# Edge counts of a graph network packed two to a PSUM word and evicted as 16-bit pairs by one engine

### What does this kernel compute?

```python
def _sage_conv(x, src, dst, W_l, b_l, W_r):
    agg = segment_sum(x[src], dst, num_segments=N_NODES)
    cnt = segment_sum(ones_like(dst), dst, num_segments=N_NODES)
    mean = agg / jnp.maximum(cnt, 1.0)[:, None]
    out = mean @ W_l.T + b_l + x @ W_r.T
    ...
for _ in range(STEPS):
    t = jnp.einsum('nd,kod->kno', h, W_et) + b_et[:, None, :]
    msg = t[etypes, src]
    a = segment_sum(msg, dst, num_segments=n_nodes)
    h = _gru_cell(a, h, W_ih, b_ih, W_hh, b_hh)
```

### What was edited?

Before, a node's matmul had 125 columns: a one-hot over 4 types x 25 tiles, and one over 25 tiles. Now it has 63. The one-hot over the tile is multiplied by weights that depend on the type, 1 for types 0 and 2 and 256 for types 1 and 3, in two sets of 25 columns (types 0 and 1, types 2 and 3). Thirteen further columns hold the counts over all types, two tiles to a word. A PSUM value is then the sum of one count and 256 times another, and as a 16-bit integer it is two bytes, which the later matmuls read as fp8 values with a step of two bytes. A PSUM group is 8 nodes instead of 4, and there are two groups of buffers instead of four. ScalarE makes both evictions of each group; the second one goes straight to the place where the SAGE layers read it. The eight shifted copies are gone, and one gather of 64 slots takes the place of two of 32. Keys are transposed once, as one code, and taken apart afterwards in 16-bit integers.

```diff
-HQ = K * Q + Q
+QH = -(-Q // 2)
+HQ = 2 * Q + QH
+RG = 8
+NG = P // RG
...
-            copies = shifted.rearrange("(c n) r -> c (n r)", c=COPIES)
-            with sp.Fori(0, COPIES) as c:
-                sp.dma_start(copies[bass.ds(c, 1), :].rearrange("o (a b) -> (o a) b", a=P),
-                             keys_dram[bass.ds(c * STEP, NR * RUN)].rearrange("(a b) -> a b", a=P))\
-                  .then_inc(s["shifted_out"], 16)
...
-                sp.wait_ge(s["all_out"], (m + 1) * 24 - short * 6 if short else (m + 1) * 24)
-                sp.dma_start(wide[:, bass.ds(m * (Q * 2 * P), Q * 2 * P)],
-                             ublk[:, half].rearrange("p q h d -> p (q h d)")).then_inc(s["au_stored%d" % half], 16)
...
+            runs = keys_dram.rearrange("(r f) -> r f", f=STEP)
             for q in range(Q):
-                for half in range(2):
-                    pool.indirect_dma_start(sloti[:, q * SLOTS + half * RUN:q * SLOTS + (half + 1) * RUN], None,
-                                            shifted, bass.IndirectOffsetOnAxis(ap=row_at[:, half, q:q + 1], axis=0))\
-                        .then_inc(s["slots_in0" if q < 2 * FIRST else "slots_in"], 16)
+                pool.indirect_dma_start(sloti[:, q * SLOTS:(q + 1) * SLOTS], None,
+                                        runs, bass.IndirectOffsetOnAxis(ap=row_at[:, q:q + 1], axis=0))\
+                    .then_inc(s["slots_in0" if q < 2 * FIRST else "slots_in"], 16)
...
-            def build(it, first):
+            def build(it2, first=False, halves=(0, 1)):
                 for buf in range(2):
-                    pe.wait_ge(s["oh_ready"], it * 2 + (buf + 1))
-                    for g4 in range(4):
-                        g = buf * 4 + g4
+                    it = it2 * 2 + buf
+                    pe.wait_ge(s["oh_ready"], it + 1)
+                    for j in range(2):
                         if not first or buf:
-                            pe.wait_ge(s["typed_out"], it * 8 + (g - 3))
-                            if g4 < 3:
-                                pe.wait_ge(s["all_out"], it * 6 + (buf * 3 + g4 - 2))
-                        for h in range(2):
-                            for i in range(4):
-                                r = g4 * 4 + i
-                                ins = pe.matmul(B[:, 2 * g4 + h, i * HQ:(i + 1) * HQ],
+                            pe.wait_ge(s["evacuated"], it * 2 + (j - 1))
+                        for i in range(RG):
+                            r = j * RG + i
+                            for h in halves:
+                                ins = pe.matmul(B[:, 2 * j + h, i * HQ:(i + 1) * HQ],
                                                 oh_low[64 * h:64 * h + 64, buf, r // 2, :, r % 2],
                                                 oh_high[64 * h:64 * h + 64, buf, r // 2, :, r % 2],
                                                 start=True, stop=True)
                         ins.then_inc(s["ps_ready"], 1)
...
-                    edges = au[:, pairs, q, :] if z == SC else au[:, 2 * c, q, 0:FEW]
+                    edges = au[:, 4 * c:4 * c + 4, q // 2, :, q % 2] if z == SC else au[:, 4 * c, q // 2, 0:FEW, q % 2]
...
-                a4 = atile[i].bitcast(F8).rearrange("p (k q d) -> p k q d", k=K, q=Q)
+                a4 = atile[i].bitcast(F8).rearrange("p (t q d e) -> p t e q d", t=2, q=Q, e=2)
...
+            def move(m, half, g, halves=2):
+                act.wait_ge(s["ps_ready"], m * NG + (g + 1))
+                made = B[:, 2 * (g % 2):2 * (g % 2) + halves, 0:RG * HQ].rearrange("p h (i x) -> p h x i", i=RG)
+                typed = blk[:, half, 0:halves, :].rearrange("p h (x r) -> p h x r", r=P)
+                act.activation(typed[:, :, :, RG * g:RG * (g + 1)], made[:, :, 0:2 * Q, :], ACT.Copy)
+                act.activation(au16[:, bass.ds(m * 2, halves), :, RG * g:RG * (g + 1)], made[:, :, 2 * Q:HQ, :], ACT.Copy)\
+                   .then_inc(s["evacuated"], 1)
...
+            def slot_codes(m0, m1):
                 at = slice(m0 * P, m1 * P)
...
+                link(dve.tensor_tensor(unlike[:, at].rearrange("p (q j) -> p q j", j=SLOTS),
+                                       sloti[:, at].rearrange("p (q j) -> p q j", j=SLOTS),
+                                       node_key[:, 2 * m0:2 * m1].unsqueeze(2).to_broadcast([P, 2 * (m1 - m0), SLOTS]),
+                                       ALU.bitwise_xor))
+                dve.tensor_single_scalar(code[:, at], unlike[:, at], 32767.0, ALU.min).then_inc(s["codes_made"], 1)
+
+            def slot_parts(m0, m1, g):
                 at = slice(m0 * P, m1 * P)
                 dve.wait_ge(s["kt_copied"], g)
...
+                dve.tensor_single_scalar(tile16[:, at], slot16[:, at], -K * P, ALU.bitwise_and)
+                dve.tensor_single_scalar(lane16[:, at], slot16[:, at], K * (P - 1), ALU.bitwise_and)
...
+            def pair(m, its=4):
                 for u in range(2 * its):
                     at, buf = bass.ds(m * P + u * GR, GR), u % 2
...
+                    tiles = oh_tile[:, buf]
+                    dve.tensor_tensor(tiles, tiles2[:, :, :].unsqueeze(1).to_broadcast([P, GR // 2, 2 * QH, 2]),
+                                      pairwise(tile16).to_broadcast([P, GR // 2, 2 * QH, 2]), ALU.is_equal)\
+                       .then_inc(s["tile_hot"], 1)
+                    one_hots(buf, GR, P, lanes2, lane16, at, oh_low)
+                    dve.wait_ge(s["tile_hot"], it + 1)
+                    for k in range(2):
+                        dve.tensor_tensor(oh_high[:, buf, :, k * Q:(k + 1) * Q, :], tiles[:, :, 0:Q, :],
+                                          pairwise(weigh[:, k, :]).to_broadcast([P, GR // 2, Q, 2]), ALU.mult)
+                    two = tiles.rearrange("p i (c o) e -> p i c o e", o=2)
+                    dve.scalar_tensor_tensor(out=oh_high[:, buf, :, 2 * Q:HQ, :], in0=two[:, :, :, 1, :], scalar=BYTE,
+                                             in1=two[:, :, :, 0, :], op0=ALU.mult, op1=ALU.add).then_inc(s["oh_ready"], 1)
...
+            pair(0)
             norm_scales(1, 0, Q, H_SCALE)
+            dve.wait_ge(s["slots_in"], (Q - 2 * FIRST) * 16)
+            slot_codes(FIRST, M)
+            pair(1)
+            slot_parts(FIRST, M, G2)
...
+            with dve.Fori(2, M - 1) as m:
+                pair(m)
+            pair(M - 1, its=FEW_IT)
```

More of the change, by code:

```diff
@@ L81 @@
 FEW_IT = -(-FEW // (2 * GR))
-A_SCALE = 0.125
+FEW_G = FEW_IT * 2 * GR // RG
+ALL_G = (M - 1) * NG + FEW_G
+BYTE = 256.0
+BYTE_SCALE = 2.0 ** -9
 H_SCALE = 4096.0
-UNSCALE = 1.0 / (A_SCALE * H_SCALE)
+UNSCALE = 1.0 / (BYTE_SCALE * H_SCALE)
+TW = 2 * Q * P
+UW = QH * P
 F8 = mybir.dt.float8e4
 U8 = mybir.dt.uint8
+U16 = mybir.dt.uint16
+I16 = mybir.dt.int16
 def dense_kernel(nc, x, src_r, dst_r, typ_r, weights, biases, b_et, consts, out, redo):
@@ L94, in sb @@
             return ctx.enter_context(nc.sbuf_tensor("d_" + name, shape, dt))
-        adj = nc.dram_tensor("adj", [Q2, P, K * Q * P], U8, kind="Internal").ap()
+        adj = nc.dram_tensor("adj", [Q, P, TW], U16, kind="Internal").ap()
         keys_dram = nc.dram_tensor("keys_dram", [P * KW], I32, kind="Internal").ap()
-        shifted = nc.dram_tensor("shifted", [COPIES * NR, RUN], I32, kind="Internal").ap()
         inv_dram = nc.dram_tensor("d_inv_dram", [2, Q, P], F32, kind="Internal").ap()
@@ L147, in dense_kernel @@
         at0 = 10 * KW
[L148 to L165, removed]
@@ L166, in dense_kernel @@
-        iota2 = sb("iota2", [P, P, 2], F16)
-        low_n, high_n = 2 * GR * P // 2, 2 * GR * HQ // 2
-        work = sb("work", [P, low_n + high_n])
+        sloti = widef[:, at0:at0 + SL].bitcast(I32)
+        unlike = widef[:, at0 + SL:at0 + 2 * SL].bitcast(I32)
+        code, valid = (widef[:, at0 + i * SL:at0 + (i + 1) * SL] for i in range(2, 4))
+        node_key = sb("node_key", [P, Q2], I32)
+        tot, base, shift_q, nils = (sb("small%d" % i, [P, Q]) for i in range(4))
+        found = sb("found", [LOW, HIGH])
@@ new lines, in dense_kernel @@
+        inv_any = [sb("inv_any%d" % i, [P, Q]) for i in range(2)]
+        inv_anyT = sb("inv_anyT", [Q, 2 * P])[:, :]
+        upper = sb("upper", [LOW, P])[:, :]
+        row_at = sb("row_at", [P, Q], I32)
+        slot16 = sb("slot16", [P, M * P], I16)
+        lane16 = sb("lane16", [P, M * P], I16)
+        tile16 = sb("tile16", [P, M * P], I16)
+        weigh = sb("weigh", [P, 2, M * P], F16)
+        iota2 = sb("iota2", [P, P, 2], I16)
+        lanes2 = sb("lanes2", [P, P, 2], I16)
+        tiles2 = sb("tiles2", [P, 2 * QH, 2], I16)
@@ L170, in dense_kernel @@
+        work = sb("work", [P, 8 * SC])
+        low_n, high_n, tile_n = 2 * GR * P // 2, 2 * GR * HQ // 2, 2 * GR * 2 * QH // 2
+        hot = work[:, :].bitcast(F16)
         oh_low = work[:, 0:low_n].bitcast(F16).rearrange("p (b i c e) -> p b i c e", b=2, c=P, e=2)
```

(193 more changed lines are left out.)

115 lines of the change are left out of this document (34 added, 81 removed).

### What does the profiler show before the change?

How to read it: one execution, slowest core, us unless ns; L and a number is a source line. 1 busy time by engine, 2 the same in 40 slices (tenths; PEclk the granted TensorE clock), 3 DMA queues, 4 the chain that set the end, 5 groups by cost and what they waited for, 6 DMA issues and landing times.

```text
span 1667.5 us, 27346 instructions
## 1 busy us (share of the span) xinstructions
PE 1409.8 (85%) x9752; PEld 844.5 (51%) x9752; DVE 710.2 (43%) x1604; ACT 532.0 (32%) x1016; POOL 101.9 (6%) x85
## 2 busy tenths in 40 slices
PE   3433555555999988999999989999999899999996
PEld 3332555555444444555555555555555555555553
DVE  7879999999486661111111111111111111111113
ACT  0754999999222333111111111111111111111111
POOL 2885000000000000000000000000000000000000
PEclk9995555555899987999999999999999999999997
DMA  6140334243501013323333233333331333333311
GB/s 201 31 185 1 133 162 196 100 195 167 208 1 39 0 40 119 119 118 118 118 125 140 89 118 118 118 121 134 140 142 53 118 118 125 137 144 139 123 39 40
DMA packets 24221, 188.93 MB, mean 113 GB/s; under 512 B 2944, under 2 KB 7161, under 8 KB 11001
## 3 DMA queue, kind: packets, MB, share of 16 engines
q1 hardware_dynamic: 22585, 187.68, 29.4%
q0 software_dynamic: 1600, 0.82, 0.4%
HBM read 133.20 MB, written 47.95 MB: 109 GB/s over the span
## 4 chain that ended last, share of the span: by engine, by line
PE 79%; ACT 5%; DVE 5%; issue 4%; POOL 4%; DMA 2%; SPq 1%; ACTq 0%; DVEq 0%; POOLq 0%
PE banks L563 47%; PE banks L388 9%; ACT d_blk L705 4%; PE banks L578 4%; PE banks L523 4%; PE banks L524 4%; POOL d_wide L307 4%; PE banks L586 2%; PE banks L587 2%; PE banks L589 1%; PE banks L588 1%; DVE d_wide L986 1%; PE banks L455 1%; PE banks L538 1%; PE banks L448 1%
## 5 line engine op out<-in xcount | busy, mean ns | idle before, releaser
L563 PE MATMUL banks<-d_wide,d_rows 128*128 128x512 fp8e4 (+1 forms) x3750 | 818.1, 375 | 3.0 <-DMA d_wide<-adj 1.8
L563 PEld LDWEIGHTS banks<-d_wide,d_rows 128*128 128x128 f16 x3750 | 368.7, 99 | 397.0 <-issue 3.5
L388 PE MATMUL banks<-d_work 64*128 64x125 f16 x3200 | 187.7, 302 | 158.3 <-ACT d_blk L705 106.4
L705 ACT ACTIVATE d_blk<-banks 128x800 fp8e4<-128x800 f32 x400 | 311.4, 856 | 28.6 <-PE banks L388 28.3
L388 PEld LDWEIGHTS banks<-d_work 64*128 64x128 f16 x3200 | 161.6, 134 | 184.6 <-DVE d_ublk L1002 155.0
L1201 DVE SCALAR_TENSOR_TENSOR d_work<-banks,d_bias,d_work 128x128 f32<-128x128 f32 (+1 forms) x75 | 26.1, 348 | 498.6 <-ACT d_work L835 498.6
L834 ACT ACTIVATE d_work<-banks,d_brz 128x128 f32<-128x128 f32 (+1 forms) x75 | 27.4, 365 | 537.9 <-PE banks L589 537.9
L901 DVE TENSOR_TENSOR d_work<-d_iota,d_klow 128x2048 f16<-128x2048 f16 x100 | 121.7, 1217 | 1.0 <-PE banks L388 0.7
L1193 DVE SCALAR_TENSOR_TENSOR d_blk<-banks,d_blk 128x128 f32 x72 | 21.0, 292 | 234.0 <-ACT d_blk L823 234.0
L1002 DVE TENSOR_SCALAR d_ublk<-banks 128x200 fp8e4<-128x200 f32 x300 | 104.5, 361 | 5.8 <-ACT d_blk L705 4.8
L823 ACT ACTIVATE d_blk<-banks 128x128 f32 x72 | 20.0, 278 | 246.1 <-PE banks L571 246.1
(11 more groups left out here) (187 smaller groups left out, 1089.5 us busy)
## 6 DMA issues: line engine op xcount, KB each, us to landing
d_wide<-adj SPq DMA_DIRECT2D x73, 1600.0 KB, 6.8
adj<-d_blk SPq DMA_DIRECT2D x13, 3200.0 KB, 9.5
d_wide<-d_ublk SPq DMA_DIRECT2D x13, 800.0 KB, 10.8
shifted<-keys_dram SPq DMA_DIRECT2D x8, 404.0 KB, 6.4
d_blk<-d_inv_dram SPq DMA_DIRECT2D x2, 1600.0 KB, 9.5
out<-d_xr SPq DMA_DIRECT2D x6, 256.0 KB
d_w<-weights SPq DMA_DIRECT2D x1, 1088.0 KB
d_wide<-dst_r SPq DMA_DIRECT2D x2, 408.0 KB, 4.8
```

What stands on the lines that cost most here:

```text
L388: ins = pe.matmul(B[:, 2 * g4 + h, i * HQ:(i + 1) * HQ], oh_low[64 * h:64 * h + 64, buf, r // 2, :, r % 2], oh_high[64 * h:64 * h + 64, bu ...
L563: ins = pe.matmul(B[:, bank, 0:K * few], part[:, q, :], a4[:, :, q, 0:few], start=q == 0 and part is hi, stop=q == last_q and part is lo)
L705: act.activation(tiles[:, :, :, 4 * g:4 * g + 4], made[:, :, 0:K * Q, :], ACT.Copy, scale=A_SCALE, saturate=False).then_inc(s["typed_out"], 1)
```

### How fast was the old version?

| | us |
|---|---|
| time, median of 3 runs (lowest to highest) | 1669.26 (1669.08 to 1669.35) |
| span of the profiled execution | 1667.5 |
| TensorE matmuls busy | 1409.8 |
| VectorE busy | 710.2 |
| ScalarE busy | 532.0 |
| GpSimd busy | 101.9 |

### Faster or slower?

Run time went down by 5.7%.

| | before | after |
|---|---|---|
| time, us, median (lowest to highest) | 1669.17 (1666.34 to 1669.35) | 1573.46 (1572.98 to 1573.68) |
| ratio, with 95% interval | | 0.9429 (0.9416 to 0.9443) |
| span of the profiled execution | 1667.5 | 1571.1 |
| TensorE matmuls busy | 1409.8 | 1328.5 |
| VectorE busy | 710.2 | 618.3 |

What follows compares the result with a forecast made beforehand. The prediction took ScalarE to set the pace of the build rounds; 67 us from 84 shorter rounds plus 27 us from earlier resumption gave 94 us saved, so 1575 us, range 1545 to 1610.

Steps and rivals of the forecast that it cites:

- Who set the pace before: Steady build before the change: ScalarE's evictions (3.06 plus 0.36 us) set a round of about 3.2 us; TensorE idles 1.27 us.
- The round after, 2.4 us by the prediction: Steady build after the change: a round of 16 nodes falls from about 3.2 to 2.4 us.
- The step that failed: Changed build round: two PSUM buffers put matmuls, eviction and handovers in series, about 0.95 + 1.05 + 0.4 us.
- its own sum: VectorE's work per changed build round: 1.94 us plus 208 elements at about half rate, 2.2 us in all.
- This term: The 84 build rounds after the pause: 0.8 us saved in each, 67 us in all.
- The start, 27 us by the prediction: Ahead of the 84 rounds: remaining keys begin near 75 us, building resumes near 122 instead of 149.52, 27 us sooner.
- The risk that was named: Later products: every-second-byte reads halve TensorE's rate, 818.1 us grows by about that much, time near 2390; slower given 0.06.

### Why was the prediction right?

The forecast was 1575 us, and 1573.46 us were measured (1669.17 before). The direction and the two sources of the gain were right: less work in each build round of 16 nodes, and an earlier start. Which engine sets the length of a round was half right for the kernel before and wrong for the changed one. The main cause is that **the change took work off two engines at once, both of which were full**: in the kernel before, VectorE was busy for 49.89 and ScalarE for 49.96 of 50 us in the steady build. A round fell from 3.25 to 2.28 us on average, and 84 rounds gave 80.8 of the 96.4 us by which the profiled span fell. That the sum came out within 2 us is luck: three errors nearly cancelled.

- **Who set the pace before.** The prediction said that ScalarE did. That was half of it. Halving ScalarE's typed eviction in the kernel before saved only 7.0 us; taking away VectorE's one-hot of 100 typed columns saved 10.8 us; both together saved 75.5 us (1593.08 us) and brought the round to 2.29 us, with matmuls of 125 columns as before. TensorE's row in the timeline, with its 1.27 us of waiting, had named ScalarE as the releaser, which is who came last; a nearly equal second stood behind it.
- **The round after, 2.4 us by the prediction.** It is 2.26 us in the steady stretch. The step that failed is the one that summed matmuls, eviction and hand-over of two PSUM buffers in series (0.95 + 1.05 + 0.4 us). VectorE sets the round: it is busy for 50.00 of 50 us, and its own sum had been right (2.2 us), while TensorE made both groups of a round in one stretch without waiting for a buffer. Without VectorE's multiplications by the type weights the changed kernel's round fell to 1.95 us (1533.44 us in all), with the same two buffers, and ScalarE was full. The prediction also kept 1.87 us for TensorE's 32 matmuls; with 63 columns instead of 125 they take 1.09 us at the same granted clock of 0.50. This term was 67 us and measured 80.8.
- **The start, 27 us by the prediction.** The gathers did start 4.4 us sooner (30.88 us), and the remaining keys came at 78.52 us where 75 was said. But building resumed at 129.63 us and not at 122, so the term gave 19.9 us. Of the 7.6 us by which it resumed later than said, 3.5 came with the keys, and 4.1 behind them, where the prediction allowed 47 us and 51.1 passed. One gather stood for 14.10 us while VectorE ran the first pair of tiles without a gap; with reads of PSUM put between VectorE's operations there none took more than 2.54 us, and the kernel took 1570.76 us, 2.7 us less. Later VectorE stood beside GpSimd's long operations:

```profile
103.05 8.45 POOL L312 TENSOR_SCALAR d_rows<-d_rows 128x3200 f32<-128x3200 f32 x1
103.26 8.62 DVE L954 TENSOR_SCALAR d_lane<-d_slot 128x1408 int16<-128x1408 int16 x1
111.56 3.02 POOL L314 CAST d_xr<-d_rows 128x3200 f16<-128x3200 f32 x1
111.80 3.16 DVE L956 TENSOR_SCALAR d_weigh<-d_slot 128x1408 int16<-128x1408 int16 x1
114.67 6.38 POOL L316 TENSOR_TENSOR d_xr<-d_rows,d_xr 128x3200 f16<-128x3200 f32 x1
114.88 6.55 DVE L957 TENSOR_SCALAR d_weigh<-d_slot 128x1408 int16<-128x1408 int16 x1
121.47 0.53 DVE L958 TENSOR_SCALAR d_weigh<-d_weigh 128x1408 f16<-128x1408 int16 x1
```

  In this timeline of the changed kernel (start, us, engine, line) each of three operations of VectorE lasts about as long as GpSimd's operation beside it, 8.62, 3.16 and 6.55 us; the next one, alone, takes 0.53 us. The kernel before has three such operations at the same stage, beside operations of GpSimd of 8.67, 3.02 and 6.75 us, so the change kept this loss and did not make it:

```profile
128.50 8.51 DVE L986 TENSOR_SCALAR d_wide<-d_khigh 128x1408 f16<-128x1408 f16 x1
137.04 3.41 DVE L987 TENSOR_TENSOR d_ksrc<-d_ksrc,d_wide 128x1408 f16<-128x1408 f16 x1
140.49 6.44 DVE L986 TENSOR_SCALAR d_wide<-d_khigh 128x1408 f16<-128x1408 f16 x1
```

  The prediction had said that VectorE would still meet them. Which operations make up the 4.1 us is not shown.
- **What the prediction left out.** The SAGE layers became 4.1 us longer. Three type thresholds are now made with an operation on two tensors, 1.88 us each, where the kernel before had one on a single tensor (three in 1.58 us). They stand ahead of a mean for which TensorE waits:

```profile
446.53 3.69 DVE L1124 SCALAR_TENSOR_TENSOR d_weigh<-d_lane,d_tile 128x1664 f16<-128x1664 int16 x2
450.14 1.88 DVE L1124 SCALAR_TENSOR_TENSOR d_slot<-d_lane,d_tile 128x1664 f16<-128x1664 int16 x1
451.95 0.68 DVE L1028 SCALAR_TENSOR_TENSOR d_work<-banks,d_blk 128x512 f32<-128x512 f32 x1
...
453.52 2.05 PE L433 MATMUL banks<-d_work,d_w 128*128 128x512 f32 x2 [3.92 <-issue]
```

  TensorE idles 3.92 us, and its next two matmuls take 2.05 us (1.12 in the kernel before). With the same operations made one update later, the wait went with them (4.58 us there), so they cause it; the kernel then took 1576.20 us, 2.7 us more, 2.4 of them lost ahead of the 84 rounds. A place for them that costs nothing was not tried.
- **The risk that was named.** Had reading every second byte halved TensorE's rate, some 818 us would have been lost. It cost nothing: 376 ns for a matmul of 512 columns, 375 before.

The errors, 13.8 us too little for the rounds, 7.1 too much for the start (149.52 less 122 is 27.5 us, put at 27) and 4.1 for SAGE, leave 2.6 us; less 0.2 us in the GRU steps and the output, that is the difference between the 94 us summed and the 96.4 us of the spans.

### What carries over to other kernels?

A wait names the engine that came last; before pricing its relief, add up the busy time of every engine in that stretch, since a second full one takes nearly all of the gain away (7.0 and 10.8 us alone, 75.5 us together). Price a new round as the largest of the engines' own sums, and add hand-overs in series only where rows show that the buffers run out. When a change makes an engine's stream gapless, or swaps an operation on one tensor for one on two, look at which engines run beside it there and at the places where another engine waits for it.

### What did the runs show of the hardware?

- One of GpSimd's gathers took 14.10 us, where others took 0.94, while VectorE ran operations with two SBUF inputs back to back; it ended with that stream. Two that began earlier in the same stream took 1.24 and 1.96 us, so the stream does not hold every gather. With reads of PSUM between VectorE's operations none took more than 2.54 us. The Trainium skill, "GPSIMD Engine Reference", section "1. Specifications", says that GpSimd shares its SBUF interfaces with VectorE and that instructions with two SBUF inputs contend for them; the trace agrees, with 14.10 us for the one gather.
- The operation on two 16-bit tensors with a scalar took 1.88 us for 1664 elements, and the one on a single tensor 0.53 us (1.58 us for three). The comparison of two 16-bit tensors kept its speed with integers: 1.21 us for 2048 elements, 1.22 in half precision before. The Trainium skill, "VectorE: DVE Perf Modes", section "The perf-mode tier table (the rule you actually need)", gives 1224 ns for 2048 elements of two bf16 tensors in SBUF; the trace agrees, with 1.21 and 1.22 us for 16-bit integers and half precision.
- 800 PSUM elements leave through ScalarE as 16-bit integers in 0.84 us, as fp8 bytes in 0.86 us (mean of the steady build): packing two counts in a word about halved ScalarE's time per typed count.
